# A decoder layer on one core: straight programs for TensorE and ScalarE, and another order of the operations on all five engines

**Profiler page.** How to read it: one execution, slowest core, us unless ns; L and a number is a source line. 1 busy time by engine, 2 the same in 40 slices (tenths; PEclk the granted TensorE clock), 3 DMA queues, 4 the chain that set the end, 5 groups by cost and what they waited for, 6 DMA issues and landing times.

```text
span 1748.3 us, 30594 instructions
## 1 busy us (share of the span) xinstructions
PE 1578.0 (90%) x10670; PEld 1246.3 (71%) x10670; DVE 1457.7 (83%) x2282; ACT 1497.6 (86%) x2284; POOL 1343.2 (77%) x744
## 2 busy tenths in 40 slices
PE   6257699999999999999999999999999998999997
PEld 2035377777777777877777777877777777777876
DVE  6889998988989898998989898898989898994321
ACT  5656689999999998999989998999999998996652
POOL 2999888797969789797978889697978878793000
PEclk9566899999999999999999999999999999999999
DMA  4212112121211112121211212121212212120000
GB/s 174 61 46 74 47 59 61 44 76 43 78 39 57 54 56 74 38 78 39 80 39 49 67 55 75 38 73 38 73 37 61 67 46 65 47 57 7 7 1 13
DMA packets 78164, 95.96 MB, mean 55 GB/s; under 512 B 38449, under 2 KB 38449, under 8 KB 77745
## 3 DMA queue, kind: packets, MB, share of 16 engines
q1 hardware_dynamic: 78000, 93.85, 17.8%
HBM read 89.11 MB, written 4.72 MB: 54 GB/s over the span
## 4 chain that ended last, share of the span: by engine, by line
ACT 35%; PE 28%; DVE 15%; issue 13%; POOL 8%; ACTq 0%; DVEq 0%; POOLq 0%
PE y_ps L414 7%; ACT decay L934 7%; ACT hid L943 7%; DVE state L1537 5%; POOL state L1778 4%; ACT L943 4%; ACT L934 4%; PE a_ps L562 3%; DVE in_ps L1530 3%; POOL ysum L1787 3%; PE h_ps L404 2%; DVE par L1454 2%; PE f_ps L404 2%; ACT x L949 2%; PE f_ps L406 2%
## 5 line engine op out<-in xcount | busy, mean ns | idle before, releaser
L1778 POOL TENSOR_TENSOR state<-state,c_all 128x1024 f32<-128x1024 f32 x256 | 630.0, 2466 | 167.7 <-DVE state L1537 167.6
L1787 POOL TENSOR_TENSOR ysum<-ysum,state 128x1024 f32<-128x1024 f32 x256 | 608.4, 2377 | 22.7 <-POOL state L1778 0.4
L1537 DVE TENSOR_TENSOR_SCAN state<-decay,in_ps 128x1024 f32<-128x1024 f32 x256 | 584.4, 2283 | 28.7 <-ACT decay L934 8.8
L414 PEld LDWEIGHTS y_ps<-w2s,hid 128*128 128x128 f32 x4096 | 493.3, 192 | 61.7 <-issue 41.4
L414 PE MATMUL y_ps<-w2s,hid 128*128 128x128 f32 x4096 | 509.4, 277 | 13.5 <-DVE acc L1521 13.1
L934 ACT ACTIVATE decay<-dt,par 128x504 f32<-128x504 f32 x512 | 336.3, 704 | 26.2 <-DVE state L1537 16.3
L1530 DVE TENSOR_TENSOR in_ps<-b_ps,du 128x1024 f32<-128x1024 f32 x256 | 313.7, 1226 | 48.6 <-PE b_ps L594 45.2
L943 ACT ACTIVATE hid<-h_ps,par 128x512 f32<-128x512 f32 x256 | 176.8, 691 | 66.1 <-PE h_ps L406 62.4
L594 PE MATMUL b_ps<-bc,select_r 128*128 128x512 f32 x256 | 147.9, 578 | 55.6 <-DVE in_ps L1530 46.4
L1521 DVE SCALAR_TENSOR_TENSOR acc<-y_ps,par,acc 128x128 f32<-128x128 f32 x448 | 125.1, 342 | 79.4 <-PE y_ps L414 79.1
L943 ACT ACTIVATE hid<-f_ps,par 128x512 f32<-128x512 f32 x256 | 176.8, 690 | 15.3 <-PE f_ps L406 13.6
(11 more groups left out here) (154 smaller groups left out, 2608.2 us busy)
## 6 DMA issues: line engine op xcount, KB each, us to landing
c_all<-c_rows SPq DMA_DIRECT2D x256, 256.0 KB, 3.2
ctxs<-ctx_t SPq DMA_DIRECT2D x32, 256.0 KB, 5.2
xt<-x_t SPq DMA_DIRECT2D x16, 256.0 KB, 4.9
x<-x_tok SPq DMA_DIRECT2D x16, 256.0 KB, 3.7
out<-acc SPq DMA_DIRECT2D x16, 256.0 KB, 3.4
hid<-w SPq DMA_DIRECT2D x1, 2048.0 KB, 8.1
w2s<-w SPq DMA_DIRECT2D x1, 2048.0 KB, 12.5
par<-params SPq DMA_DIRECT2D x1, 1005.5 KB, 5.0
```

Source lines behind the costliest of these rows:

```text
L414: mm = pe.matmul(y_ps[:, t * P:(t + 1) * P], hid[:, u % HID_RING, t * P:(t + 1) * P], w2s[:, u * D:(u + 1) * D], start=j == 0, stop=j == H ...
L1537: dve.tensor_tensor_scan(state_of(S, n).rearrange("p h t -> p (h t)"), decay[:, n % DECAY_RING].rearrange("p h t -> p (h t)"), in_ps[:].re ...
L1778: pool.tensor_tensor(h, h, c_all[:, n % C_RING, :].unsqueeze(1).to_broadcast([P, HALVES, TOK]), ALU.mult).then_inc(prod_done, 1)
L1787: pool.tensor_tensor(ysum[:, q], ysum[:, q], state_of(S, n), ALU.add).then_inc(add_done, 1)
```

**Starting point.**

| | before |
|---|---|
| median of three runs | 1747.56 us |
| the profiled execution's own time | 1750.06 us |
| its span | 1748.3 us |
| mean granted TensorE clock | 0.959 |
| TensorE matmul busy | 1578.0 us (90%) |
| ScalarE busy | 1497.6 us (86%) |
| VectorE busy | 1457.7 us (83%) |
| GpSimd busy | 1343.2 us (77%) |
| chain that ended last | ACT 35%, PE 28%, DVE 15%, issue 13%, POOL 8% |
| table loads of ScalarE | 103 before decay, 102 before gelu, 17 before ln, 15 before the silu of x; 1283 ns each |
| keys' projection (16 iterations), first to last start | 110.5 to 1583.0 us, so 98.2 us for an iteration |

**Reference program.**

```python
def reference(x, ctx_1024, ...):
    # Mamba: xz = x @ W_in.T; x_conv = silu(conv(x_in)); dt = softplus(dt_lo @ W_dt.T + b_dt)
    #   h = exp(dt * A) * h + dt * B * x_conv;  y = sum_n h * C      (16 states, 256 channels)
    #   y = (y + x_conv * D) * silu(z);  y @ W_out.T
    x = _layernorm(x + _L0_attn_ref(x, ...), axis=-1)
    # attention over the 64 context tokens, 16 heads of 8
    x = _layernorm(x + _L0_xattn_ref(x, ctx_1024, ctx_1024, ...), axis=-1)
    # 8 experts 128 -> 512 -> 128 with gelu (tanh form), combined by the softmax of the top 2
    x = _layernorm(x + _L0_ffn_ref(x, ...), axis=-1)
    return x
```

**Modification.** The hardware loops of TensorE and ScalarE go; both get all iterations as straight code. In the iterations from 2 on, the pieces of the order are moved on all five engines; no operation is added, removed or resized. On ScalarE one of the moves takes the first half of the silu of the gate out of the group with the other three and puts it between two gelus.

```diff
-        def run(eng, iteration):
-            first, last = max(START.values()), CHUNKS - 2
-            for it in range(min(START.values()), first):
-                iteration(it, it % 2)
-            with eng.Fori(first, last, 2) as it:
-                iteration(it, 0)
-                iteration(it + 1, 1)
-            for it in range(last, CHUNKS + max(START.values())):
+        def run(iteration):
+            for it in range(min(START.values()), CHUNKS + max(START.values())):
                 iteration(it, it % 2)
...
 # SyncE (DMA issues)
                     load_c(S, 1 - p, 11)
+                    load_xt(S, it, p)
                     load_c(S, 1 - p, 12)
...
-                    load_xt(S, it, p)
+                    load_c(S, 1 - p, 15)
+                if A is not None:
+                    load_xtok(A)
...
 # TensorE
                         hidden(it, O, 30)
+                        project(O, 6, 1)
+                        hidden(it, O, 31)
                     if A is not None:
                         out_proj(it, A, p, 0)
-                    if O is not None:
-                        hidden(it, O, 31)
-                        project(O, 6, 1)
...
                     if M is not None:
-                        project(M, 3, 0)
...
-                        project(M, 3, 2)
+                        project(M, 3, 2)
+                        project(M, 3, 3)
+                    if X is not None:
                         x_tap(it, X, 1 - p, 0, 2)
...
 # ScalarE
                     if S is not None:
                         step_decay(S, 1 - p, 3, 0)
-                        step_decay(S, 1 - p, 3, 1)
                     if O is not None:
                         gelu(O, 30)
                         gelu(O, 31)
                     if S is not None:
+                        step_decay(S, 1 - p, 3, 1)
+                    if M is not None:
+                        expert_exp(M)
...
                         gelu(M, 18)
                         gelu(M, 19)
+                    if O is not None:
+                        ln_scale(O, 2, acc[:, p], 2)
                     if X is not None:
                         x_copy(X, 1 - p, 0)
+                    if S is not None:
+                        z_silu(S, 0)
                     if M is not None:
                         gelu(M, 20)
                         gelu(M, 21)
-                    if A is not None:
-                        att_copy(A)
...
                         x_silu(X, 1 - p, 0)
+                    if S is not None:
+                        z_silu(S, 1)
+                    if X is not None:
                         x_copy(X, 1 - p, 1)
-                    if S is not None:
-                        z_silu(S, 0)
-                        z_silu(S, 1)
-                    if X is not None:
                         x_silu(X, 1 - p, 1)
...
 # VectorE
                         scan(S, 0)
+                    if O is not None:
+                        combine(O, p, 5)
+                    if S is not None:
                         scan_input(S, 1 - p, 1)
-                    if O is not None:
-                        combine(O, p, 5)
...
 # GpSimd
                     product(S, 3)
+                    product(S, 4)
                     add(S, 1 - p, 3)
-                    product(S, 4)
```

More of the change, by code:

```diff
@@ L358, in iteration @@
                     load_c(S, 1 - p, 14)
-                    load_xt(S, it, p)
+                    load_c(S, 1 - p, 15)
+                if A is not None:
+                    load_xtok(A)
+                if F is not None:
+                    load_c(F, p, 0)
+                    load_c(F, p, 1)
                 if A is not None:
                     load_ctx(A)
-                if S is not None:
-                    load_c(S, 1 - p, 15)
                 if F is not None:
-                    load_c(F, p, 0)
+                    load_c(F, p, 2)
                 if O is not None:
@@ L697, in iteration @@
                         hidden(it, O, 26)
+                        hidden(it, O, 27)
                     if A is not None:
@@ L700, in iteration @@
                     if O is not None:
-                        hidden(it, O, 27)
                         hidden(it, O, 28)
@@ L736, in iteration @@
                         project(O, 7, 1)
-                    if M is not None:
-                        hidden(it, M, 0)
+                        project(O, 7, 2)
                     if A is not None:
@@ L741, in iteration @@
                     if O is not None:
-                        project(O, 7, 2)
                         project(O, 7, 3)
+                    if M is not None:
+                        hidden(it, M, 0)
+                        hidden(it, M, 1)
                     if A is not None:
@@ L746, in iteration @@
                     if M is not None:
-                        hidden(it, M, 1)
+                        hidden(it, M, 2)
+                        hidden(it, M, 3)
                     if S is not None:
@@ L750, in iteration @@
                     if M is not None:
-                        hidden(it, M, 2)
-                        hidden(it, M, 3)
                         hidden(it, M, 4)
+                        hidden(it, M, 5)
                         project(M, 0, 0)
-                        hidden(it, M, 5)
                         hidden(it, M, 6)
                         hidden(it, M, 7)
+                    if S is not None:
+                        broadcast_b(S, 1 - p, 6)
                     if A is not None:
@@ L760, in iteration @@
                         scores(it, A, 0, 1)
-                    if S is not None:
-                        broadcast_b(S, 1 - p, 6)
                     if M is not None:
                         project(M, 0, 1)
+                    if A is not None:
+                        scores(it, A, 1, 0)
+                    if M is not None:
+                        project(M, 0, 2)
                     if F is not None:
@@ L767, in iteration @@
                     if A is not None:
-                        scores(it, A, 1, 0)
                         scores(it, A, 1, 1)
                     if M is not None:
-                        project(M, 0, 2)
                         project(M, 0, 3)
+                    if A is not None:
+                        q_proj(it, A, 1)
+                    if M is not None:
+                        hidden(it, M, 8)
                     if S is not None:
                         broadcast_b(S, 1 - p, 7)
-                    if A is not None:
-                        q_proj(it, A, 1)
+                    if M is not None:
+                        comb_transposed(it, M, 1 - p)
                     if F is not None:
@@ L779, in iteration @@
                     if M is not None:
-                        hidden(it, M, 8)
-                        comb_transposed(it, M, 1 - p)
                         project(M, 1, 0)
                         project(M, 1, 1)
-                        project(M, 1, 2)
                     if A is not None:
                         probs_transposed(it, A, 0, 0)
+                        probs_transposed(it, A, 0, 1)
+                    if M is not None:
+                        hidden(it, M, 9)
+                        project(M, 1, 2)
                     if S is not None:
@@ L789, in iteration @@
                     if A is not None:
[L790 to L793, removed]
                         values(it, A, 0, 0)
+                        values(it, A, 0, 1)
                     if M is not None:
@@ L821, in iteration @@
                         scores(it, A, 2, 1)
-                        scores(it, A, 3, 0)
-                    if S is not None:
-                        broadcast_b(S, 1 - p, 11)
                     if M is not None:
+                        hidden(it, M, 14)
                         hidden(it, M, 15)
                     if A is not None:
+                        scores(it, A, 3, 0)
                         scores(it, A, 3, 1)
@@ L840, in iteration @@
                     if S is not None:
+                        z_half(it, S, 1 - p, 1)
+                    if A is not None:
+                        probs_transposed(it, A, 2, 1)
+                    if M is not None:
+                        hidden(it, M, 16)
+                    if S is not None:
                         broadcast_b(S, 1 - p, 12)
-                        z_half(it, S, 1 - p, 1)
+                    if M is not None:
+                        hidden(it, M, 17)
                     if A is not None:
@@ L857, in iteration @@
                     if M is not None:
-                        hidden(it, M, 19)
+                        project(M, 3, 1)
                     if A is not None:
                         probs_transposed(it, A, 3, 1)
+                    if M is not None:
+                        hidden(it, M, 18)
                     if X is not None:
                         x_tap(it, X, 1 - p, 0, 3)
```

(108 more changed lines are left out.)

66 lines of the change are left out of this document (13 added, 53 removed).

**Estimate beforehand.** TensorE and ScalarE were taken to bound the kernel together. From 1747.6 us, less 2 and 14, plus 6, came about 1738, raised to 1741 us because moves may also make waits; range 1716 to 1764.

**Outcome.** Slower: a run takes 0.61% more time than it did.

After the change the kernel takes 1758.4 us (median of five runs, 1755.33 to 1764.02), against 1747.56 us before: 1.0061 times the time, 95% interval 1.0039 to 1.0082. It became slower by 0.6%, where 1741 us was forecast. The profiled execution took 1764.02 us, at the upper end of its runs, so the two traces differ by a few us more than the medians do.

What follows compares the result with a forecast made beforehand.

Steps and rivals of the forecast that it cites:

- The rest of the order: Projections and copies moved between TensorE's and gelu's mutual waits: 1 us for each of 14 full iterations, 14 us gained.
- The silu move: Silu between gelu 19 and gelu 20 on ScalarE: two more table loads, costing 0.4 us an iteration, 6 us in all.
- the idle of 1.70 and 0.45 us: ScalarE's idle around the moved silu, expected to hide all but 1.0 us of 3.2 us of loads and silu.
- what comes back at the end of the iteration: ScalarE time regained at the iteration's end by moving the silu: 0.6 us.
- Straight code: TensorE's and ScalarE's hardware loops replaced by straight code: 2 us gained for all ten looped iterations.
- take the same time with the same busy time: Two mid-span stretches, one looped and one already straight, judged equal, so loop removal was put at only 2 us.
- The way to the other side: Idle before gelu 20 vanishes, both loads stand on ScalarE's path: about 1782 us at worst; slower by over 0.2%: 0.33.
- if half of it is hidden: Milder slower case: half of the 14 times 2.57 us of ScalarE table loads hidden, giving 1760 us.

**Why the prediction was wrong.**

The main cause of the 0.6% is two moves, one on ScalarE and one on the DMA queue, that cost more than the straight code gained. With the gate's silu put back beside the other silus, the kernel after fell from 1758.4 to 1748.0 us; with the context load issued early again instead, to 1749.4; with both, to 1742.0, or 0.9957 of before (0.9943 to 0.9970). From the other side: straight code alone took 1740.7 us (0.9952 of before), with the silu moved as well 1751.0, and with the DMA queue's new order on top 1757.3, which is within the interval of the whole change.

**The rest of the order was to give 14 us.** This was the step that failed most. The prediction took a fifth of the waits between TensorE and gelu as a gain, with no move of the diff behind it. With both costly moves undone, the new order took 1742.0 us, and the old order in straight code 1740.7; the intervals, 0.9943 to 0.9970 and 0.9939 to 0.9966, overlap almost wholly. The many other moves on TensorE, ScalarE, VectorE and GpSimd are worth nothing that these runs can tell. The waits that the gain was to come from did not shrink: over the same four iterations, with both moves undone, TensorE's weight loads waited 15.0 us for gelu (11.5 before the change) and gelu 10.6 us for its matmuls (9.7). An iteration in the middle of the trace, from one keys' projection to the next, even took 98.8 us in the new order against 98.4 in the old one in straight code; but the medians differ by 1.4 us alone, and the profiled execution of the first was the slowest of its six, so it is not shown that this costs time.

**The DMA queue's order had no term at all.** The prediction priced only engines, and put the queue's moves at nothing without a word. The kernel issues these loads from one program, in order. The context load, whose own condition is only the projection of values, had stood before the last C row of the chunk, and was put behind the load of x_tok, which waits for the end of the attention. In the trace its issue moved from 31 us ahead of the reader to about 6 us ahead (1098.66 to 1104.89 us), and it takes 5.4 us to land. TensorE waited for it in all 15 iterations that load one, 23.2 us in total. Undone in the kernel after, this was worth 9 us, and 6 us with the silu put back first; the whole new order of the queue, put into the old order of the engines, cost 5 us.

**The silu move was to cost 6 us, and cost 7 to 11.** The mechanism was right, and the size was not. Gelu and silu don't share a table set here: the move alone brought 30 loads of 1.283 us, two an iteration and 38.5 us in all (28 loads net over the whole change). Undone in the kernel after, it was worth 10 us; with the context load already early, 7; in the old order in straight code it cost 10 to 11. The idle before the gelu that follows the moved silu hid part of it, as forecast. After the idle of 1.70 and 0.45 us 1.0 us was to be left over; in straight code with this move alone the next table load behind these gelus came 1.07 us later, so that step held. The term that was mis-sized is what comes back at the end of the iteration: not 0.6 us but 0.39. The silu's old place there got 0.51 us shorter, and ScalarE lost 0.12 us of that again between the norm and the load for the next gelu. So 0.68 us was left in an iteration and not 0.4, and 14 times that is 9.5 us.

The Trainium skill, "ScalarE: Activation LUTs", section "What ACT_TABLE_LOAD costs", puts the load at about 1283 ns, and the trace agrees to the digit. The same section adds a drain of about 1380 ns for a total of about 2.66 us a switch. No run here shows that part: in the kernel after, the last instruction under the old table starts at 1097.49 us and takes 0.71, the load for silu starts at 1098.22 and the silu at 1099.52, so a switch costs about 1.3 us, and the measurement decides.

**Straight code was to give 2 us, and gave 7 to 8.** It was judged from a stretch of two iterations in the loop and one outside it that "take the same time with the same busy time". The two stretches, 196 and 197 us, were cut by hand at those lengths, so their equal length was no measurement at all. And the one in the loop, from 1092 to 1288 us, held no turn of the loop but the last 0.37 us of one: TensorE's idle at the turn ends at 1092.37 us, and behind this trip the loop is left. Measured by the starts of the keys' projection, two iterations took 197.8 to 200.7 us where a turn lay between, 196.5 us in that last trip, and 196.8 us with straight code. The row that shows the turns stood in the waits: before the first matmul of a trip TensorE was idle with nothing to wait for, four times, 8.4 us together, and ScalarE 5.7 us. With the loops removed alone, both lines are gone and the time is 0.48% less. The Trainium skill, "Runtime: NRT & Kernel Launch", section "Instruction fetch mechanics", says that a taken branch to a target outside the instructions at hand stalls the engine until they are fetched. An idle of 1.7 to 2.3 us on TensorE at each turn, and none in straight code, is in line with that, though no run here tells fetching from the other work of a branch, and this cause stays open.

**The way to the other side** was named with its mechanism, table loads that stand on ScalarE's path, and with 1760 us "if half of it is hidden"; by the prediction's own terms, 1747.6 less 2 and plus half of 36, that is 1764. The outcome, 1758.4, came near either, but with 7 to 11 of 38 us of loads in the time and the late transfer beside them, against a larger gain of straight code, so that the nearness is luck. The range held the time; the direction was wrong.

**What to carry to other kernels.**

Price a reorder move by move: for each instruction that changes place ask which table it needs, and for each DMA issue what stands ahead of it in its queue and when its reader comes, since a transfer behind a late wait is late whatever its own condition is. Two moves out of several dozen decided this change, and each showed in one line of the trace: a table load in a new place, and a wait for a DMA that was not there before. A reorder with no named wait that it removes has an expected gain of zero. To compare the pace of two stretches, take the starts of the same instruction in each iteration, never windows that were cut to a length.

**What the runs showed of the hardware.**

A turn of a hardware loop can leave a mark beyond its idle. In the kernel before, the 10 us around two of the four turns ran at a granted clock below 1.00, the first at 0.84 and the one at 1090 us at 0.88, and TensorE was busy 7.87 and 7.78 of them:

```profile
489.50:499.50 10.00, 7.87 (x45) 6.69 (x44) 6.76 (x13) 8.27 (x13) 8.89 (x8) 0.84 0.17 57
...
1086.00:1096.00 10.00, 7.78 (x46) 6.54 (x45) 6.67 (x12) 8.40 (x14) 8.85 (x8) 0.88 0.22 57
```

The same place as the second in straight code alone had 1.00, and TensorE busy 9.62:

```profile
1080.00:1090.00 10.00, 9.62 (x58) 7.27 (x56) 9.13 (x14) 9.94 (x18) 9.77 (x9) 1.00 0.22 55
```

After the 2.22 us of idle, a 512-column matmul took 0.63 us at 1093.68 us, where others take 0.39 to 0.40, as at the lower of the two levels, 1.2 GHz. The turns between, with 2.30 and 1.73 us of idle, stayed at 1.00, so the length of the idle alone does not tell which. The two iterations around a turn took 3.8 and 2.9 us more than in straight code where the clock fell, and 1.6 and 0.9 us more where it did not. The late context load did the same twice in the profiled execution of the kernel after, the slowest of its five: behind waits of TensorE of 2.32 us (until 405.22 us) and 1.66 us (until 904.19 us) 512-column matmuls took 0.63 us each, and the 10 us around each wait had a granted clock of 0.83.
